# One attention and feed-forward layer on one core: TensorE takes the work of a unit in another order

**Profile.** How to read it: one execution, slowest core, us unless ns; L and a number is a source line. 1 busy time by engine, 2 the same in 40 slices (tenths; PEclk the granted TensorE clock), 3 DMA queues, 4 the chain that set the end, 5 groups by cost and what they waited for, 6 DMA issues and landing times.

```text
span 1236.9 us, 30632 instructions
## 1 busy us (share of the span) xinstructions
PE 1180.5 (95%) x11482; PEld 946.0 (76%) x11482; DVE 999.2 (81%) x1856; ACT 1025.3 (83%) x2010; POOL 976.7 (79%) x651
## 2 busy tenths in 40 slices
PE   8999999899999999889999999999999999999898
PEld 7888878788777778668778778787787787876653
DVE  3668887787999997779889889898898898988643
ACT  4788788868788888889989899899898998999530
POOL 2778788667788889888889888888898898899332
PEclk9999999999999999999999999999999999999999
DMA  7879797965698776873094354441663544321300
GB/s 232 226 212 239 243 280 215 260 173 164 205 295 253 212 232 185 232 195 90 25 209 127 79 129 110 111 120 36 146 153 83 129 102 118 95 74 36 107 1 34
DMA packets 131011, 190.76 MB, mean 154 GB/s; under 512 B 13168, under 2 KB 71792, under 8 KB 130480
## 3 DMA queue, kind: packets, MB, share of 16 engines
q1 hardware_dynamic: 130864, 188.80, 55.8%
HBM read 133.18 MB, written 54.39 MB: 152 GB/s over the span
## 4 chain that ended last, share of the span: by engine, by line
PE 52%; ACT 19%; issue 10%; DVE 10%; DMA 6%; SPq 3%; POOL 0%; ACTq 0%; POOLq 0%; DVEq 0%
PE psum L457 12%; PE psum L472 11%; ACT e L689 9%; PE psum L485 9%; PE psum L517 5%; ACT mixT L697 5%; DVE nmax L865 5%; PE psum L567 4%; DMA q_raw<-in_wff 3%; PE psum L633 3%; PE psum L542 3%; PE psum L644 2%; DMA w_ternary<-q_tern 1%; SPq L1265 1%; PE psum L554 1%
## 5 line engine op out<-in xcount | busy, mean ns | idle before, releaser
L865 DVE TENSOR_REDUCE nmax<-psum 128x1 f32<-128x1024 f32 x512 | 623.9, 1219 | 138.5 <-PE psum L472 136.3
L689 ACT ACTIVATE e<-psum,nmax 128x1024 f32<-128x1024 f32 x512 | 582.9, 1139 | 94.3 <-DVE nmax L865 89.7
L1142 POOL TENSOR_TENSOR e<-e 128x1024 f32<-128x1024 f32 x254 | 603.5, 2376 | 21.2
L1139 POOL TENSOR_SCALAR e<-e,coef 128x1024 f32<-128x1024 f32 x254 | 284.5, 1120 | 155.0 <-DVE coef L876 151.7
L472 PE MATMUL psum<-k_st,q_st 96*128 96x512 f32 x1024 | 361.4, 434 | 27.8 <-ACT e L689 24.6
L697 ACT ACTIVATE mixT<-psum 128x512 f32<-128x512 f32 x512 | 319.4, 624 | 39.3 <-PE psum L485 36.3
L485 PEld LDWEIGHTS psum<-ident,e 128*128 128x128 f32 x2048 | 256.5, 140 | 70.8 <-issue 2.3
L485 PE MATMUL psum<-ident,e 128*128 128x128 f32 x2048 | 307.9, 272 | 2.0 <-ACT mixT L697 2.0
L472 PEld LDWEIGHTS psum<-k_st,q_st 96*128 96x128 f32 x1024 | 170.9, 192 | 72.4 <-ACT e L689 32.8
L517 PE MATMUL psum<-mixT,v_st 128*32 128x128 f32 x4096 | 138.1, 276 | 0.0
L517 PEld LDWEIGHTS psum<-mixT,v_st 128*32 128x32 f32 x4096 | 104.1, 109 | 21.5 <-issue 17.6
(11 more groups left out here) (117 smaller groups left out, 1269.7 us busy)
## 6 DMA issues: line engine op xcount, KB each, us to landing
k_st<-qk_parts SPq DMA_DIRECT2D x189, 256.0 KB, 5.1
q_st<-qk_parts SPq DMA_DIRECT2D x189, 128.0 KB, 3.1
q_raw<-in_wff SPq DMA_DIRECT2D x48, 352.0 KB, 6.0
qk_parts<-p_out_lo SPq DMA_DIRECT2D x64, 256.0 KB, 2.8
qk_parts<-p_out_hi SPq DMA_DIRECT2D x64, 256.0 KB, 3.8
p_w_raw<-in_w SPq DMA_DIRECT2D x40, 256.0 KB, 5.1
v_st<-v_rows SPq DMA_DIRECT2D x16, 512.0 KB, 6.1
w_ternary<-q_tern SPq DMA_DIRECT2D x24, 176.0 KB, 5.5
```

The lines of the kernel that those rows point to most:

```text
L689: nc.scalar.activation(e[:, n % E_RING, a, :], score_bank[a].rearrange("p b k -> p (b k)"), ACT.Exp, bias=nmax[:, a, n % 2:n % 2 + 1], acc ...
L865: nc.vector.tensor_reduce(nmax[:, a, n % 2:n % 2 + 1], score_bank[a], axis=AX.XY, op=ALU.max, negate=True).then_inc(maxed[a], 1)
L1139: nc.gpsimd.tensor_scalar(e[:, n % E_RING, 1, :], e[:, n % E_RING, 1, :], coef[:, n % SUMS:n % SUMS + 1], 1.0, ALU.mult, ALU.mult).then_in ...
L1142: nc.gpsimd.tensor_tensor(e[:, n % E_RING, 0, :], e[:, n % E_RING, 0, :], e[:, n % E_RING, 1, :], ALU.add).then_inc(blended_pool, 1)
```

**Timings so far.**

- time, median of 3: 1242.62 us (1242.54 to 1243.68)
- profiled execution, its own time: 1238.71 us
- its span: 1236.9 us
- TensorE (PE) busy: 1180.5 us, 95%
- ScalarE (ACT) busy: 1025.3 us, 83%
- VectorE (DVE) busy: 999.2 us, 81%
- GpSimd (POOL) busy: 976.7 us, 79%
- chain that ended last: PE 52%, ACT 19%, issue 10%, DVE 10%, DMA 6%
- mean granted clock of TensorE: 0.994

**Computes.**

```python
attn1 = softmax(einsum('bhqd,bhkd->bhqk', q1, k1) / sqrt(32))
attn2 = softmax(einsum('bhqd,bhkd->bhqk', q2, k2) / sqrt(32))
out = einsum('bhqk,bhkd->bhqd', attn1 - lam * attn2, v)
x = layernorm(x + heads_joined(out) @ o_w.T)
g = silu(x @ ternary(w1).T) * (x @ ternary(w3).T)
x = layernorm(x + g @ ternary(w2).T)
```

**Change tried.** Only TensorE's program differs. Before, an iteration took: scores of half 0, transposes of half 0 (of the unit three back), the second part of the last unit's side job; then scores of half 1, transposes of half 1, the first part of this unit's side job. Now it takes: scores of both halves, transposes of both halves, and then both parts of this unit's side job. The second part of a side job so comes half a unit earlier. The programs of the other engines and all the waits are as they were.

```diff
             for a in range(2):
                 if u < UNITS:
                     scores(pe, u, a)
+            for a in range(2):
                 if 0 <= u - LAG < UNITS:
                     flip(pe, u - LAG, a)
-                side_job(pe, u - 1 + a, 1 - a)
+            for a in range(2):
+                side_job(pe, u, a)
             if u == UNITS + 2:
                 last_project(pe, 1)
```

**After the run.** Slower: a run takes 14.5% more time than it did.

The changed kernel takes 1423.1 us (median of 4, 1421.42 to 1426.43) beside 1242.58 us: 1.145 times, 95% interval 1.142 to 1.148. That is slower by 181 us.

What follows compares the result with a forecast made beforehand. The prediction took a closed loop between TensorE and ScalarE to bound the changed kernel: +128 us in the later stage, +16 and +8 in the earlier, head and tail unchanged, together +152 us, giving 1395 us, range 1340 to 1445.

Steps and rivals of the forecast that it cites:

- the ring: Between TensorE and ScalarE: a closed loop from scores of half 1 round to the next, 4.9 us a unit.
- a turn at 4.88 us: Feed-forward stage: about 160 units go from 4.08 to an estimated 4.88 us, +128 us.
- the gap: ScalarE idles about 1.2 us in each turn, into which only small copies of older side jobs fit.
- the rest, held up by other things already: Projection stage: the earlier units beyond about 45 of 94 lose an estimated 8 us together.
- The term of the 45 units: Projection stage: about 45 of the 94 earlier units go from 4.65 to 5.0 us, +16 us.
- +0.8 each: Units of the later stage, about 160, go from 4.08 to an estimated 4.88 us; +128 us in all.
- a possible gain: Other side: TensorE bounds, ScalarE's gap hidden, side jobs half a unit earlier remove most TensorE waits; about 1215 us; faster 0.04.

**Why the prediction was right, and where it was short.**

**The main cause.** The changed kernel is slower because in each unit, one pass of the loop, TensorE now makes the scores of half 1 ahead of transposes 0. These scores wait for the last exponential of the unit before (their PSUM banks), the transposes stand behind them on TensorE, and ScalarE's next copy waits for the transposes. So exponential 1, scores 1, transposes 0, copy 0, exponential 0, copy 1 and exponential 1 of the next unit form a ring in which each waits for the one before. Making only this exchange in the old kernel, with the side job left in two parts, took 1390.3 us against 1242.4 us: 148 of the 181 us. Opening that ring at its other end, by letting ScalarE take the exponential before the copy in each half, brought this kernel to 1295.2 us with TensorE's program unchanged: 95 of the 148 us. The other 53 us don't come back. There the exponentials wait 195.2 us for maxima, and what ScalarE's turned order costs by itself, in the kernel before, was not measured.

**That the ring sets the pace** was foretold, and the trace bears it out. In the feed-forward stage the prediction put a turn at 4.88 us from durations of the kernel before; the changed kernel ran units 128 to 248 at 4.92 us on average, and the kernel with only the exchange at 4.89 us. One turn with two pieces of a side job on ScalarE, followed link by link in the trace, came to 5.03 us. A stronger sign than the mean is its evenness. The stage repeats over twelve units with different side jobs. Before, their mean times went from 3.65 to 4.99 us, and after the change from 4.60 to 5.27 us, eight of the twelve within 0.1 us of 4.95 us. TensorE's load hardly shows any more.

**Why ScalarE could not fill the gap.** The engine waits at copy 0 though other work is ready. In the turn that was followed (scores of half 1 from 804.57 us, copy 0 from 805.84 us, exponential 0 from 806.33 us), this is the row of the maximum that exponential 0 needs:

```profile
804.07 1.22 DVE L867 TENSOR_REDUCE nmax<-psum 128x1 f32<-128x1024 f32 x1 [0.23 <-PE psum L472]
```

Its result was there from 805.29 us. ScalarE idled for 1.05 us until copy 0, and exponential 0 began only behind that copy. The Trainium skill, "PSUM — Partial Sum Buffer", section "Engine vs sequencer instructions", says that ScalarE's queue is strictly first in, first out, and that matmuls start and complete in program order. By those two rules the ring closes; the trace agrees, with exponential 0 held up 1.04 us behind the copy ahead of it (805.29 to 806.33).

**The earlier stage was under-sized.** The prediction gave the units beside the projections +24 us: 45 of 94 units would go from 4.65 to 5.0 us, +16, and the rest, held up by other things already, would lose 8. Measured up to unit 97 it was +39 us. The term of the 45 units is the one that was too small. By the starts of exponential 1, 63 of these units took less than 5 us before, 4.51 us on average, and 5.09 us after the change: +36 us. The other 31 took 5.66 us before and 5.68 us after, +1 us. The last 2 us come from the first three units. So the long units did hide the ring, but there were fewer of them than thought, and the short ones had more to lose. With the exchange of scores and transposes alone it was +28 us up to this unit. That this is near the forecast is partly luck: the 63 short units lost 35 us, and the long ones gained 9.

**The stretch between the stages was missed.** Units 97 to 116 grew by 29 us, 1.5 us each, where +0.8 each, 15 us, was in the sum. With only the exchange they grew by 18 us. In the changed kernel TensorE's clock was granted at half in part of this stretch, as the last section shows. From 547 to 652 us its mean was 0.82; over the same units it was 1.00 before and 0.93 with only the exchange. Two units at half clock, from 569 to 580 us, took 5.50 us each, and those from 616 to 641 us, at the full clock, 4.96 to 5.01 us.

**The second half of the change was not priced.** The prediction counted the side job in one piece only as a possible gain. Alone in the old kernel it costs 88 us (1330.1 us). In the changed kernel less of this is added: 33 us more than with the exchange alone, 22 us of it before unit 116. A likely reason, not tested, is that the ring already leaves slack on TensorE. The costs don't add up: 88 and 148 are more than 181.

**What stays open** is that smaller cost. Part of it can be read off: with the side job in one piece and nothing else changed, TensorE's side jobs waited 69 us for a bank still in use, against 17 us before. In two kernels that both have the exchange and the exponential ahead of the copy on ScalarE, dividing the side job took the time from 1359.7 to 1295.2 us, and these waits from 50 to about 1 us. A loop over two units that has the side job between scores 1 and the next scores 0 was a tempting reason; it forecast no difference between those two kernels, and it also put the whole side job ahead of scores 1 at no cost, where 1285.4 us were measured, 43 us more than before. It is not the explanation as it was put. That the waits for the bank make up much of the difference is read from the traces; no run took that wait alone away. They can't be the whole of it: with the whole side job ahead of scores 1 there is no such wait, and still those 43 us are lost, while TensorE's waits for exponentials grow from 24.6 to 81.4 us. The granted clock, 0.978 with the undivided and 0.992 with the divided side job in the two kernels above, is a further difference that no run took apart.

Of the 1423 us the forecast of 1395 us was 28 us short: 15 us in the earlier stage, 14 us between the stages, and about none in the stage that carries most of the loss.

**What to carry to other kernels.**

When two engines feed each other in both directions inside one iteration, write down which instruction each engine is stuck behind: moving a ready instruction (the transposes) behind one that waits can close a ring, whose length is the sum of all its members, whatever the busy shares say. Work for the partner engine belongs ahead of the wait for that engine. A long filler between two waits is worth splitting: here it was 65 us (1359.7 to 1295.2 us). A nearly equal time per unit over units of unequal work is a sign of such a ring.

**What was not expected of the hardware.**

TensorE's granted clock fell to half while the kernel waited little at a time. In the changed kernel, at units whose iteration has no side job, TensorE did scores and transposes only and then waited for exponentials. Windows of 5 us (busy time and count of PE, PEld, DVE, ACT, POOL, then granted clock, DMA share, GB/s):

```profile
560.00:565.00 5.00, 2.37 (x13) 1.57 (x13) 4.12 (x9) 3.68 (x10) 4.74 (x6) 0.96 0.98 209
565.00:570.00 5.00, 4.01 (x12) 2.70 (x12) 1.86 (x5) 2.94 (x6) 4.21 (x3) 0.50 0.49 133
```

TensorE's timeline in the same stretch:

```profile
560.78 1.04 PE L485 MATMUL psum<-ident,e 128*128 128x128 f32 x8
563.22 0.73 PE L472 MATMUL psum<-k_st,q_st 96*128 96x512 f32 x2 [1.40 <-ACT e L691]
564.97 1.22 PE L472 MATMUL psum<-k_st,q_st 96*128 96x512 f32 x2 [1.02 <-ACT e L691]
565.99 1.91 PE L485 MATMUL psum<-ident,e 128*128 128x128 f32 x8
```

After waits of 1.40 and 1.02 us the same scores took 1.22 us instead of 0.73, and the eight transposes 1.91 us instead of 1.04: the granted clock is 0.50 of full, 1.2 GHz instead of 2.4. Both are members of the ring, so here the slow clock lengthens each turn. The Trainium skill, "TensorE: Matmul & The Clock Gate", Part 1, "The HAM clock gate", says that the clock has these two levels and that idling takes it to the lower one; the trace agrees: TensorE was busy for 2.37 of the 5 us from 560 us, and 0.50 was granted from 565 to 570 us. Over the whole execution the mean clock was 0.973 (0.994 before), and 0.988 with the exchange of scores and transposes alone, where 148 of the 181 us are lost already; what the clock costs was not measured apart.
